# Router products moved into the stage in front, routing cut in three pieces, weight splits moved in a kernel with gated experts

### What does this kernel compute?

```python
def _L1_ffn_ref(x, Wg, Wu, Wd, Wr, temperature):
    ...
    E = 8
    I = 1024 // (E // 2)                        # 256
    def _routing_weights(x, Wr, temperature):
        inh = jax.nn.sigmoid(x @ Wr / temperature)
        in_zone = (inh >= GOLDEN_LOWER) & (inh <= GOLDEN_UPPER)
        dist = jnp.abs(inh - GOLDEN_CENTER)
        w = jnp.exp(-dist / 0.1) * in_zone.astype(x.dtype)
        wsum = w.sum(axis=-1, keepdims=True)
        no_expert = wsum < 1e-08
        fb = jnp.exp(-dist / 0.3)
        _, top2 = jax.lax.top_k(fb, 2)
        fb_mask = jax.nn.one_hot(top2, E, dtype=x.dtype).sum(axis=-2)
        fb_w = fb * fb_mask
        fb_w = fb_w / jnp.clip(fb_w.sum(axis=-1, keepdims=True), 1e-08)
        w = jnp.where(no_expert, fb_w, w)
        wsum = w.sum(axis=-1, keepdims=True)
        return w / jnp.clip(wsum, 1e-08)
    weights = _routing_weights(x, Wr, temperature)
    gate = jnp.einsum('btd,edi->beti', x, Wg)
    up = jnp.einsum('btd,edi->beti', x, Wu)
    h = jax.nn.silu(gate) * up
    e_out = jnp.einsum('beti,eid->betd', h, Wd)
    return jnp.einsum('bte,betd->btd', weights, e_out)
...
x = _layernorm(x + _L1_xattn_ref(x, ctx_1024, ...), axis=-1)     # stage_ctx, prefix "g_"
x = _layernorm(x + _L1_ffn_ref(x, L1_ffn_Wg, ...), axis=-1)      # stage_h
```

### Which lines change?

The router's product of tile i-1 is issued by TensorE in `stage_ctx` ahead of the transposition of tile i, into columns 256 to 383 of bank 7; only tile 15 is left to `stage_h`, at its start (job "logits"). The routing becomes three jobs: "bumps" (sigmoid, distance and the two exponentials; the absolute value goes from ScalarE to VectorE as max(-d, d)), "rank" (the comparison of each expert with every other), placed behind "up" 0, and "weigh" (the rest), behind "up" 1. The split of expert 1 comes behind "rank", that of expert n+1 in front of "up" n for n from 1 to 6, and the split of the third weight of expert 0 in front of "up" 0.

```diff
--- before.py
+++ after.py
@@ -1181,6 +1181,8 @@
             elif kind == "xt":
                 i, = a
                 bank_free(7)
+                if i and not first:
+                    K.experts.route(K, pe, XT, i - 1)
                 pe.wait_ge(yb_dve, i + 1)
                 transposed(K, pe, YY if first else X, i % 4 if first else i, 7, xt_pe)
                 free[7] = [(xt_act, i + 1)]
@@ -2883,6 +2885,13 @@
         for w, n in enumerate(("L1_ffn_Wg", "L1_ffn_Wu", "L1_ffn_Wd")):
             dma(sp, self.raw[e % 2][:, w, :, :], A[n][e].rearrange("(c p) n -> p c n", p=128)).then_inc(*self.w_in[e % 2].up())
 
+    def route(self, K, pe, XT, i):
+
+        pe.wait_ge(self.wr_in, 2)
+        for k in range(2):
+            ins = mm(pe, K.bank(7)[:, 256 + 8 * i:264 + 8 * i], XT[:, k, 128 * i:128 * i + 128], self.WR[:, k, :], k == 0, k == 1)
+        return ins
+
     def load_router(self, sp, A):
         dma(sp, self.WR, A["L1_ffn_Wr"].rearrange("(c p) n -> p c n", p=128)).then_inc(*self.wr_in.up())
         dma(sp, self.TE[:, 0:1],
@@ -2912,29 +2921,33 @@
 
     out_in = K.landing()
     wh_act, wl_dve, xh_act, xl_dve, lt_pool, r_pe, z_dve, inh_act = K.signals(8)
-    cen_dve, abs_act, w_act, fb_act, route_dve = K.signals(5)
+    dist_dve, ranked_dve, w_act, fb_act, route_dve = K.signals(5)
     up_pe, silu_act, pr_dve, hh_act, hl_dve, down_pe, acc_dve = K.signals(7)
     var_dve, sd_act, nm_dve, x_dve, x_act = K.signals(5)
     CENTER, LOWER, UPPER = float(np.exp(-1.0)), float(0.5 - np.log(4.0 / 3.0)), 0.5
 
     def schedule():
+        yield "logits",
         yield "split_w", 0, 0
         yield "split_x", 0
         yield "split_w", 0, 1
-        yield "route",
+        yield "bumps",
+        yield "split_w", 0, 2
         for n in range(33):
             tb, e = divmod(n, 8)
+            if 1 <= n < 7:
+                for w in range(3):
+                    yield "split_w", n + 1, w
             if n < 32:
                 yield "up", n
-                if n == 0:
-                    yield "split_w", 0, 2
-                if n == 1:
-                    yield "weigh",
+            if n == 0:
+                yield "rank",
+                for w in range(3):
+                    yield "split_w", 1, w
+            if n == 1:
+                yield "weigh",
             if n:
                 yield "down", n - 1
-            if n < 7:
-                for w in range(3):
-                    yield "split_w", n + 1, w
             if e == 5 and tb < 3:
                 yield "split_x", tb + 1
             if n == 26:
@@ -2951,12 +2964,8 @@
         K.behind(pe)
         for job in jobs:
             kind, *a = job
-            if kind == "route":
-                pe.wait_ge(Q.wr_in, 2)
-                for i in range(16):
-                    for k in range(2):
-                        ins = mm(pe, bank(7)[:, 8 * i:8 * i + 8], XT[:, k, 128 * i:128 * i + 128], WR[:, k, :], k == 0, k == 1)
-                ins.then_inc(*r_pe.up())
+            if kind == "logits":
+                Q.route(K, pe, XT, 15).then_inc(*r_pe.up())
             elif kind == "up":
                 n, = a
                 tb, e = divmod(n, 8)
@@ -2992,11 +3001,7 @@
         v.step(v.e.reciprocal(rs[:, k, :], rs[:, k, :]))
         return tt(v, r3(n), r3(n), rs[:, k, :].unsqueeze(2).broadcast_to([128, 16, 8]), ALU.mult)
 
-    def weigh_dve():
-        v.wait_ge(w_act, 1)
-        v.step(sst(v, r3("w"), r3("inh"), LOWER, r3("w"), ALU.is_ge, ALU.mult))
-        v.step(sst(v, r3("w"), r3("inh"), UPPER, r3("w"), ALU.is_le, ALU.mult))
-        summed = v.mark(red(v, rs[:, 0, :], r3("w"), ALU.add))
+    def rank():
         a = R["fb"][:, :, :].unsqueeze(2).broadcast_to([128, 16, 8, 8])
         b_ = R["fb"][:, :, :].unsqueeze(3).broadcast_to([128, 16, 8, 8])
         v.wait_ge(fb_act, 1)
@@ -3005,7 +3010,14 @@
         v.wait_ge(lt_pool, 1)
         v.step(tt(v, R8[1], R8[1], LT[:, :, :].unsqueeze(1).broadcast_to([128, 16, 8, 8]), ALU.mult))
         v.step(tt(v, R8[0], R8[0], R8[1], ALU.add))
-        v.step(red(v, r3("rank"), R8[0], ALU.add))
+        red(v, r3("rank"), R8[0], ALU.add).then_inc(*ranked_dve.up())
+
+    def weigh_dve():
+        v.wait_ge(w_act, 1)
+        v.step(sst(v, r3("w"), r3("inh"), LOWER, r3("w"), ALU.is_ge, ALU.mult))
+        v.step(sst(v, r3("w"), r3("inh"), UPPER, r3("w"), ALU.is_le, ALU.mult))
+        summed = v.mark(red(v, rs[:, 0, :], r3("w"), ALU.add))
+        v.wait_ge(ranked_dve, 1)
         v.step(sst(v, r3("fb"), r3("rank"), 2.0, r3("fb"), ALU.is_lt, ALU.mult))
         v.step(share("fb", 1))
         v.wait_ge(v.order, summed)
@@ -3035,14 +3047,18 @@
                 v.wait_ge(xh_act, tb + 1)
                 tt(v, XLo[tb % 2][:, :, :], XT[:, :, 512 * tb:512 * tb + 512], XH[tb % 2][:, :, :].bitcast(F32),
                    ALU.subtract).then_inc(*xl_dve.up())
-            elif kind == "route":
+            elif kind == "logits":
                 v.wait_ge(Q.wr_in, 2)
                 v.step(v.e.reciprocal(TE[:, 1:2], TE[:, 0:1]))
                 v.wait_ge(r_pe, 1)
-                ts(v, r3("z"), bank(7)[:, 0:128].rearrange("p (a n) -> p a n", n=8), TE[:, 1:2], None, ALU.mult,
+                ts(v, r3("z"), bank(7)[:, 256:384].rearrange("p (a n) -> p a n", n=8), TE[:, 1:2], None, ALU.mult,
                    None).then_inc(*z_dve.up())
+            elif kind == "bumps":
                 v.wait_ge(inh_act, 1)
-                ts(v, r3("dist"), r3("inh"), CENTER, None, ALU.subtract, None).then_inc(*cen_dve.up())
+                v.step(ts(v, r3("dist"), r3("inh"), CENTER, None, ALU.subtract, None))
+                sst(v, r3("dist"), r3("dist"), -1.0, r3("dist"), ALU.mult, ALU.max).then_inc(*dist_dve.up())
+            elif kind == "rank":
+                rank()
             elif kind == "weigh":
                 weigh_dve()
             elif kind == "up":
@@ -3099,12 +3115,10 @@
                 if tb > 1:
                     s.wait_ge(up_pe, 32 * (tb - 1))
                 s.e.copy(XH[tb % 2][:, :, :], XT[:, :, 512 * tb:512 * tb + 512]).then_inc(*xh_act.up())
-            elif kind == "route":
+            elif kind == "bumps":
                 s.wait_ge(z_dve, 1)
                 s.e.activation(r3("inh"), r3("z"), ACT.Sigmoid).then_inc(*inh_act.up())
-                s.wait_ge(cen_dve, 1)
-                s.e.activation(r3("dist"), r3("dist"), ACT.Abs).then_inc(*abs_act.up())
-                s.wait_ge(abs_act, 1)
+                s.wait_ge(dist_dve, 1)
                 s.e.activation(r3("w"), r3("dist"), ACT.Exp, scale=-1.0 / 0.1).then_inc(*w_act.up())
                 s.e.activation(r3("fb"), r3("dist"), ACT.Exp, scale=-1.0 / 0.3).then_inc(*fb_act.up())
             elif kind == "up":
```

### What does the profiler show before the change?

One profiled execution on the slowest core, in us unless ns is written; L12 is line 12 of the kernel. 1 busy time (PEld: TensorE's weight loads), 2 busy tenths in 40 slices (PEclk: granted clock), 3 DMA queues, 4 the chain that ended last, 5 costly groups with the idle time before them and its releaser, 6 DMA issues.

```text
span 2637.9 us, 34138 instructions
## 1 busy us (share of the span) xinstructions
PE 2340.3 (89%) x12790; PEld 1427.5 (54%) x12790; DVE 1413.7 (54%) x2155; ACT 1089.9 (41%) x2283; POOL 1158.5 (44%) x827
## 2 busy tenths in 40 slices
PE   6989999789979999989999995698888588768998
PEld 3333443357734444446444444487566456657887
DVE  6778678257635555535555532311554545445556
ACT  1667567423214444432444440322322456633223
POOL 2546547234336787865787881333431122000000
PEclk7999999989999999999999997699899799979999
DMA  6445332141100000000000010363130340011000
GB/s 126 122 84 99 67 70 63 46 111 1 1 0 6 14 14 14 14 9 1 10 14 14 13 18 5 72 173 71 17 81 33 81 99 1 1 36 37 1 1 33
DMA packets 136594, 110.29 MB, mean 42 GB/s; under 512 B 74759, under 2 KB 114165, under 8 KB 136429
## 3 DMA queue, kind: packets, MB, share of 16 engines
q1 hardware_dynamic: 99277, 107.16, 15.2%
q0 software_dynamic: 36864, 0.15, 4.1%
q10 hardware_dynamic: 288, 0.79, 0.2%
HBM read 83.11 MB, written 12.35 MB: 36 GB/s over the span
## 4 chain that ended last, share of the span: by engine, by line
PE 72%; DVE 12%; ACT 6%; DMA 3%; issue 2%; POOL 2%; SPq 2%; ACTq 0%; DVEq 0%; POOLq 0%
PE PS L115 70%; ACT g_SS L1320 3%; SPq L141 2%; POOL c_AC L119 2%; DVE g_SS L119 2%; DVE a_MX L728 1%; ACT a_P L834 1%; DVE g_st L1249 1%; PE PS L347 1%; DMA a_KS<-a_KL 1%; PE PS L1168 1%; DVE X L129 1%; DMA a_r<-a_RQ 1%; DVE f_TM L119 1%; DVE X L391 0%
## 5 line engine op out<-in xcount | busy, mean ns | idle before, releaser
L340 POOL DMA_INDIRECT adj<-e_EE,e_IX x256 | 404.1, 1578 | 459.1 <-DMA adj<-e_EE,e_IX 345.8
L119 POOL TENSOR_TENSOR c_AC<-c_AC,c_P 128x1024 f32<-128x1024 f32 x192 | 475.4, 2476 | 140.0 <-DVE c_AC L119 128.6
L1690 DVE TENSOR_REDUCE c_MX<-PS 128x2 f32<-128x1024 f32 x256 | 313.6, 1225 | 202.7 <-PE PS L115 201.9
L1770 ACT ACTIVATE c_P<-PS 128x1024 f32<-128x1024 f32 x256 | 249.7, 1023 | 220.5 <-PE PS L115 217.7
L728 DVE TENSOR_REDUCE a_MX<-PS 128x2 f32<-128x1024 f32 x256 | 303.0, 1219 | 55.3 <-PE PS L115 53.3
L834 ACT ACTIVATE a_P<-PS 128x512 f32<-128x512 f32 x512 | 270.7, 602 | 87.5 <-PE PS L115 85.3
L115 PE MATMUL PS<-c_P,c_VV 128*64 128x512 f32 x1024 | 247.7, 605 | 0.0
L124 POOL TENSOR_SCALAR e_EQ<-e_KR,e_KC 128x128 bf16<-128x128 f32 x256 | 162.0, 633 | 160.5 <-DMA e_KR<-adj_key 122.1
L115 PE MATMUL PS<-a_QS,a_KS 64*128 64x512 f32 x512 | 193.8, 460 | 21.8 <-ACT a_P L834 8.7
L115 PE MATMUL PS<-a_KS,a_QS 48*128 48x512 f32 x512 | 170.9, 477 | 10.6 <-DMA a_QS<-a_QH 4.9
L115 PEld LDWEIGHTS PS<-a_QS,a_KS 64*128 64x128 f32 x512 | 83.9, 189 | 173.2 <-ACT a_P L834 96.8
(11 more groups left out here) (476 smaller groups left out, 4581.0 us busy)
## 6 DMA issues: line engine op xcount, KB each, us to landing
e_KR<-adj_key SPq DMA_DIRECT2D x64, 256.0 KB, 3.5
f_W<-in_L_ffn_w SPq DMA_DIRECT2D x16, 1024.0 KB, 6.5
c_RB<-c_r SPq DMA_DIRECT2D x60, 128.0 KB
g_FB<-in_fside_1x16xSxS SPq DMA_DIRECT2D x8, 616.0 KB, 8.1
a_QS<-a_QH SPq DMA_DIRECT2D x32, 128.0 KB, 4.5
adj<-e_zt SPq DMA_DIRECT2D x16, 256.0 KB, 4.5
adj<-e_EE,e_IX POOLq DMA_INDIRECT x256, 3.2
d_AJ<-adj SPq DMA_DIRECT2D x8, 512.0 KB, 6.9
```

What stands on the lines that cost most here:

```text
L119: return v.e.tensor_tensor(o, a, b, op)
L340: g.e.indirect_dma_start(self.adj, bass.IndirectOffsetOnAxis(ap=self.IXE[:, k:k + 1], axis=0), self.EE[:, k:k + 1], None, compute_op=ALU.a ...
L1690: v.e.reduce_max(MX[:, w % 2, :, qt, kh], bank(0, 2).rearrange("p (h n) -> p h n", h=2), AX, negate=True).then_inc(*smax_dve.up())
L1770: s.e.activation(PB[t % NP][:, :, :].rearrange("p h n -> p (h n)"), bank(2 + 2 * (t % 2), 2), ACT.Exp, scale=0.125).then_inc(*st_act.up())
```

### How fast was the old version?

| | before |
|---|---|
| median of 3 runs | 2642.21 us (2637.25 to 2642.89) |
| the profiled execution | 2639.72 us |
| its span in the profile | 2637.9 us |
| PE (TensorE) busy | 2340.3 us, 89% |
| DVE (VectorE) busy | 1413.7 us, 54% |
| ACT (ScalarE) busy | 1089.9 us, 41% |
| POOL (GpSimd) busy | 1158.5 us, 44% |
| chain that ended last | PE 72%, DVE 12%, ACT 6%, DMA 3% |

### What was expected?

TensorE was taken to set the end, its first units waiting for VectorE; the eighth up product coming 24.5 us earlier (2392.5 against 2417.0) gave 2642.2 - 24.5 = 2617.7 us, between 2609 and 2628.

### Did it help?

Faster: a run takes 1.1% less time than it did.

| | before | after |
|---|---|---|
| median | 2642.55 us (2637.25 to 2645.5, 4 runs) | 2614.27 us (2601.61 to 2619.46, 4 runs) |
| ratio, with its 95% interval | | 0.9888 (0.9849 to 0.9927) |
| the profiled execution, its span | 2639.72 us, 2637.9 us | 2615.86 us, 2614.1 us |
| DVE's last normalisation in the stage in front begins | 2294.76 us | 2295.95 us |
| from there to the end of the span, "the stretch" | 343.1 us | 318.2 us |

The kernel became faster by 28.3 us in the medians and by 23.8 us in the spans of the two profiled executions; the interval of the ratio stands for 19 to 40 us, too wide to weigh the parts of the change. In the profile of after, all that lies ahead of the last stages came 1.2 us later, with the same instructions; without that the change is worth 25.0 us (343.1 - 318.2).

A forecast was written before the change was run, and what follows sets the result against it.

The forecast's parts named there:

- The gain is what the eighth up product comes earlier: Last stage: TensorE is saturated from the eighth up product on, which begins near 2392.5 us against 2417.0, 24.5 us gained.
- For most tiles the router's products fall into idle time: Stage in front: four router instructions cost 0.9 us per tile, for most tiles within TensorE's idle time.
- 3.5 us lost: End of the stage in front: the last four transpositions chain copy, product and transposition, estimated to lose 3.5 us.
- The ranking still stands ahead of the split of expert 1, so the second up product begins only about 1 us earlier: Last stage: VectorE's 6.2 us ranking precedes the split of expert 1; second up product begins near 2340, 1 us earlier.
- VectorE needs 11.3 us until the fourth up product, TensorE as much: Beside the first down and third up products: VectorE and TensorE need 11.3 us; fourth up product begins near 2359.3 us.
- Units follow at 8.3 us: From the fourth up product: with splits ahead of up products, units follow at 8.3 us, the eighth beginning near 2392.5.
- The way to a slower end: Saturated 190 us: granted clock falls from 1.00 to 0.84, 36 us more, about 2654 us; chance of slower 0.03.

### Why was the prediction right?

The forecast was 2617.7 us, and 2614.3 us was measured. Counted from VectorE's last normalisation in the stage in front to the end, which leaves out what varies from run to run ahead of it, the kernel took 343.1 us before and 318.2 us after: a gain of 25.0 us, where the forecast had 24.5. The main cause of the gain is the order of VectorE's work: the split of an expert's weights was moved in front of the up product of the expert before, so that TensorE no longer waits for it. With the six splits that were moved so (experts 2 to 7) put back behind the down products, and all else as changed, this stretch takes 336.1 us, 18.0 us more. The router's move gave most of the rest: alone it saves 9.9 us, and taken back out of the change it costs 7.3 us. The shares are not parts of one sum, since each depends on what else is changed: on top of the router's move the other parts together bring 15.1 us, and the 18.0 us hold in the new order of the routing.

- "The gain is what the eighth up product comes earlier": held. I had it at 2392.5 us instead of 2417.0; it began at 2393.2 us, in an execution that was 1.2 us late before the last stages began, so 24.9 us earlier by the normalisation. TensorE is saturated from there on in both kernels, at a granted clock of 1.00 (2.4 GHz), and takes 220.9 us to the end in both.
- "For most tiles the router's products fall into idle time": held. The stage in front took the same time with the products of nine tiles inside. Only the last four transpositions carry them on the chain, where I had estimated 3.5 us lost. It was 2.0 us (the last copy of the transposed tokens ended 22.3 us behind the last normalisation, before 20.4). This term was mis-sized: I had costed four products at 0.9 us each, read at a granted clock of 0.50. They took 0.6 us three times and 1.0 us once; the first of the four fell into a wait for VectorE (the copy behind it began 17.1 us behind the normalisation in both kernels), and the three transpositions behind the others took 1.3 us instead of 1.6. In the other direction, the first up product took 8.5 us where I had 7.4, as 14 of its 24 matmuls ran at the lower clock level (1.2 GHz). The two misses cancel in part.
- "The ranking still stands ahead of the split of expert 1, so the second up product begins only about 1 us earlier": held, with 2.3 us instead of 1. It began 44.5 us behind the normalisation, before 46.7, after a wait of 8.9 us, the only one of seven that is left. With the ranking put back behind the second up product, TensorE waits 2.8 us there and 5.4 us ahead of the second down product, and the kernel takes the same 291 us from the first up product to the end. So setting the ranking apart is worth nothing in this kernel; with the splits left in their old place, the new order of the routing even made the kernel 2.9 us slower than the router's move alone. I had not priced it separately.
- "VectorE needs 11.3 us until the fourth up product, TensorE as much": held. I had it at 2359.3 us; it began at 2359.9 us, right behind the second down product, and VectorE had the split for it done by 2359.2 us.
- "Units follow at 8.3 us": held, 8.34 us against the 10.1 us of before. Why each unit saves 1.8 us is seen in the old order: in VectorE's list the split of the next expert stood behind the sums of a down product, and these behind the product and the difference of the up product just done. Each up product so waited for a chain product, cast, difference, sums, split on ScalarE and VectorE (4.3 us from 2382.29 to 2386.58 us), while TensorE had only the 2.9 us of a down product to do. With only the split of expert 2 in front and the other five behind, the stretch takes 329.3 us, 11.2 us of the 18.0; the rest, 6.8 us, is the one split that stood behind the rest of the routing and the first sums.
- The way to a slower end, a lower granted clock in the saturated part, did not come: 1.00 over 211 us.

The Trainium skill, "PSUM — Partial Sum Buffer", section "Engine vs sequencer instructions", states that the queues of ScalarE, VectorE and GpSimd are strictly first in, first out. The traces agree: before the change ScalarE had cast the weights of expert 2 by 2351.8 us, yet VectorE split them only at 2363.5 us, behind the routing and the first sums, and the third up product waited 12.5 us for it, the longest of these waits.

What stays open: the medians differ by 28.3 us, the stretch by 25.0 us. The other 3 us lie within the spread of the runs (2601.6 to 2619.5 us for the changed kernel), and there is one trace of each kernel. The new place of the split of expert 1 and of the third weight of expert 0, and the absolute value on VectorE, were not run alone.

### What carries over to other kernels?

Where several engines walk one list of jobs, ask of every job which engine waits for it next and which of its own inputs comes last; preparation whose input is there early (here a weight's split) belongs in front of jobs whose input is late, not behind them. Removing work at the head of a stage is worth only what the first dependent step comes earlier, and moving a piece of a long job is worth nothing while the piece only goes from ahead of one step of the bottleneck to ahead of the next. When the run-to-run spread is as large as the part to be measured, measure from a mark in the trace just ahead of the part that changes, and check by instructions that are the same how far that measure itself spreads.

### What did the runs show of the hardware?

The same code ahead of the change does not always take the same time. In the trace of the kernel with the router's products moved alone, the part between the last score maximum of the second sublayer and the first product with the expert weights of the third took 149.5 us, in the traces of before and after 157.3 us each. The chain of waits of before, and then of that kernel, where rounds of four equal products with transpositions between them follow each other:

```profile
1690.19 1.72 PE PS L115 x4
1693.65 0.88 PE PS L115 x4
```

```profile
1665.51 1.72 PE PS L115 x4
1668.97 0.88 PE PS L115 x4
```

A round with the longer products (1.72 us) comes 3.70 us behind the one before, a round with the shorter ones (0.88 us) 2.60 us. In before the first nine rounds are long ones, in the other trace the first three. Six rounds at 1.1 us are 6.6 of the 7.8 us; the rest lies ahead of the rounds. The windows (columns as above, granted clock third from the end) show the clock that goes with it:

```profile
1680.00:1711.00 31.00, 20.71 (x87) 14.69 (x86) 12.54 (x31) 12.18 (x32) 13.33 (x9) 0.79 0.13 1
```

```profile
1672.00:1702.00 30.00, 17.77 (x96) 13.14 (x94) 13.74 (x34) 13.79 (x37) 13.41 (x9) 1.00 0.14 1
```

The mean time of the 64 products of this part was 0.43 us instead of 0.53 us. That execution was the fastest of its ten, by nearly 8 us. This is a third of what the change is worth, and says nothing about it.

The first up product begins at the lower level. In after, behind 2.3 us of idle time, it took 8.54 us, with these granted clocks:

```profile
2323.00:2329.00 6.00, 6.00 (x14) 4.76 (x15) 2.01 (x5) 4.18 (x6) 0.00 (x0) 0.50 0.28 86
2329.00:2331.60 2.60, 2.53 (x11) 1.71 (x10) 0.26 (x1) 1.11 (x2) 0.00 (x0) 1.00 0.32 104
```

In before it stood right behind the router's 64 matmul instructions, with TensorE busy throughout, and began at the lower level too; ten of its 24 matmuls ran there. The granted clock was 0.50 in a window of the router:

```profile
2318.00:2323.00 5.00, 5.00 (x26) 5.00 (x25) 1.65 (x3) 1.52 (x2) 0.00 (x0) 0.50 0.02 3
```

Each matmul of 512 columns begins 0.43 us behind the one before at the lower level (1.2 GHz) and 0.23 us behind it at the upper (2.4 GHz), 5.5 us for 24. The Trainium skill, "TensorE: Matmul & The Clock Gate", section "Wait — 56ns, not 53.3ns?", states 426.7 ns and 215.7 ns from start to start of back-to-back matmuls of 512 columns. The first agrees; the second is 12 ns less than the 227.5 ns measured here, where every matmul has a weight load of its own.
